# Narrow attention layers: causal masking moved from TensorE's mask products to GpSimd selects, and the second weighted sum behind the turns

**Trace summary.** How to read it: one execution, slowest core, us unless ns; L and a number is a source line. 1 busy time by engine, 2 the same in 40 slices (tenths; PEclk the granted TensorE clock), 3 DMA queues, 4 the chain that set the end, 5 groups by cost and what they waited for, 6 DMA issues and landing times.

```text
span 1466.8 us, 30541 instructions
## 1 busy us (share of the span) xinstructions
PE 1304.3 (89%) x9638; PEld 930.1 (63%) x9638; DVE 986.1 (67%) x3505; ACT 872.7 (59%) x1860; POOL 711.0 (48%) x968
## 2 busy tenths in 40 slices
PE   5998899999999778888887888859799999998998
PEld 2554457777777567777774455537577777776665
DVE  6567377667766689988985555523666667665566
ACT  3666556666666577877864666513566666664421
POOL 5442045555454399999983333041654444543300
PEclk9999999999999989999999999979899999999999
DMA  2007000000000200000000000052000000000000
GB/s 74 16 19 273 10 8 5 1 2 4 4 4 4 85 1 1 1 1 0 1 1 1 1 2 1 2 153 82 21 7 4 4 4 4 4 0 1 1 15 15
DMA packets 25758, 30.61 MB, mean 21 GB/s; under 512 B 4144, under 2 KB 21824, under 8 KB 25152
## 3 DMA queue, kind: packets, MB, share of 16 engines
q1 hardware_dynamic: 23056, 25.87, 5.5%
q0 software_dynamic: 1024, 2.10, 0.5%
q10 hardware_dynamic: 1584, 1.44, 0.4%
HBM read 24.29 MB, written 5.11 MB: 20 GB/s over the span
## 4 chain that ended last, share of the span: by engine, by line
PE 66%; DVE 13%; ACT 8%; issue 7%; POOL 4%; DMA 1%; DVEq 0%; ACTq 0%; SPq 0%; POOLq 0%
PE bank L1011 8%; PE bank L1046 8%; PE bank L1024 6%; PE bank L998 4%; PE bank L977 4%; DVE sb_both L2065 4%; PE bank L978 3%; PE bank L990 3%; PE bank L435 3%; PE bank L492 2%; ACT sb_KM L652 2%; ACT bank L1959 2%; PE bank L2582 2%; PE bank L2098 2%; PE bank L2099 2%
## 5 line engine op out<-in xcount | busy, mean ns | idle before, releaser
L1315 POOL TENSOR_TENSOR sb_both<-sb_both,sb_winv 128x512 f32<-128x512 f32 x256 | 261.0, 1041 | 321.6 <-DVE sb_winv L1227 321.6
L1117 ACT ACTIVATE sb_both<-sb_both,sb_wneg 128x256 f32<-128x256 f32 x512 | 253.0, 495 | 128.2 <-DVE sb_wneg L1221 128.2
L1991 POOL TENSOR_TENSOR sb_KM<-sb_OT 128x1024 f32<-128x1024 f32 x128 | 240.1, 1912 | 17.6 <-DVE sb_QT L2031 7.2
L1221 DVE CUSTOM_DVE_ANT_0 sb_both<-bank,sb_pen 128x256 f32<-128x256 f32 x512 | 182.1, 420 | 0.0
L1879 PE MATMUL bank<-sb_ident,sb_both 128*128 128x128 f32 x1024 | 137.8, 286 | 45.9 <-DVE sb_both L2065 23.6
L2065 DVE SCALAR_TENSOR_TENSOR sb_both<-sb_KM,sb_best,bank 128x1024 f32<-128x1024 f32 x128 | 158.6, 1273 | 14.4 <-ACT bank L1959 13.7
L1959 ACT ACTIVATE bank<-sb_KM 128x1024 f32<-128x1024 f32 x128 | 130.1, 1024 | 48.0 <-DVE sb_both L2065 32.7
L1879 PEld LDWEIGHTS bank<-sb_ident,sb_both 128*128 128x128 f32 x1024 | 119.4, 147 | 59.5 <-DVE sb_both L2065 33.0
L1024 PE MATMUL bank<-sb_ident,sb_both 128*128 128x128 f32 x1024 | 134.9, 275 | 16.8 <-DVE sb_QT L1234 14.4
L1024 PEld LDWEIGHTS bank<-sb_ident,sb_both 128*128 128x128 f32 x1024 | 118.8, 142 | 36.0 <-issue 22.3
L1011 PE MATMUL bank<-sb_KM 64*128 64x256 f32 x1024 | 130.1, 394 | 0.0
(11 more groups left out here) (319 smaller groups left out, 2543.8 us busy)
## 6 DMA issues: line engine op xcount, KB each, us to landing
sb_ctxT_in<-in_ctxT SPq DMA_DIRECT2D x24, 128.0 KB
routed_x<-sb_zrow SPq DMA_DIRECT2D x1, 1472.0 KB, 10.0
sb_W1ALL<-routed_x SPq DMA_DIRECT2D x5, 256.0 KB, 4.8
routed_out<-sb_both SPq DMA_DIRECT2D x5, 256.0 KB, 2.3
sb_XO<-in_ctx SPq DMA_DIRECT2D x8, 128.0 KB, 2.0
sb_WKQ<-in_WKQ SPq DMA_DIRECT2D x1, 1024.0 KB, 8.9
sb_F<-in_F SPq DMA_DIRECT2D x1, 1024.0 KB
sb_W1ALL<-in_ctxT SPq DMA_DIRECT2D x1, 1024.0 KB, 6.0
```

The costliest lines, as they stand in the source:

```text
L1117: last = act.activation(p, p, ACT.Exp, scale=-1.0, bias=wneg[:, t % 4, h, i:i + 1], accum_out=wsum[:, t % 4, h, i:i + 1])
L1221: dve.tensor_tensor_reduce(PRW[:, t % 4, h, i, :], s[:, h, i, :], mask, -1.0, BIG, ALU.add, ALU.min, wneg[:, t % 4, h, i:i + 1]).then_inc( ...
L1315: pool.tensor_tensor(p, p, winv[:, t % 4, :, i:i + 1].broadcast_to([P, 2, SEQ]), ALU.mult).then_inc(w_norm, 1)
L1991: pool.tensor_tensor(dst, s[:, h, 0, :].unsqueeze(2).broadcast_to([P, NK, NK]), s[:, h, 1, :].unsqueeze(1).broadcast_to([P, NK, NK]), ALU. ...
```

**Timings so far.**

- time, median of 3 runs: 1465.83 us (1464.59 to 1470.98)
- the profiled execution's own time: 1468.57 us
- its span: 1466.8 us, mean granted TensorE clock 0.966
- busy: TensorE products: 1304.3 us (89%)
- busy: VectorE: 986.1 us (67%)
- busy: ScalarE: 872.7 us (59%)
- busy: GpSimd: 711.0 us (48%)
- chain that ended last: PE 66%, DVE 13%, ACT 8%, issue 7%, POOL 4%

**Reference program.**

```python
def _L0_xattn_ref(Q, K, V):            # 16 heads, d_k = 8, S = 256
    ...
    scores = jnp.einsum('bhqd,bhkd->bhqk', q, k) * scale
    causal_mask = jnp.tril(jnp.ones((S, S), dtype=bool))
    scores = jnp.where(causal_mask, scores, jnp.finfo(scores.dtype).min)
    attn = jax.nn.softmax(scores, axis=-1)
    out = jnp.einsum('bhqk,bhkd->bhqd', attn, v)
    return out.transpose(0, 2, 1, 3).reshape(B, S, E)
...
x = x + _L0_xattn_ref(_layernorm(x, axis=-1), ctx_1024, ctx_1024)
x = x + _L0_ffn_ref(...)
x = x + _L1_xattn_ref(...)
x = x + _L1_ffn_ref(...)
x = x + _L2_xattn_ref(ctx_1024, _layernorm(x, axis=-1), ...)   # same mask, with Wq, bq, ... bo
...
```

**Patch.** In every batch but the last of each narrow layer the mask products leave the three turned rounds, and the exponentials then run on unmasked scores. GpSimd afterwards sets the probabilities above the diagonal to zero in place, by three affine selects per batch: one over the whole first round (16 blocks of 128 x 128) and one over the diagonal half of each of the two others (8 blocks of 128 x 128). The weighted sums of these batches wait for the selects instead of the exponentials. The last batch keeps its mask products. On TensorE the second weighted sum moves behind the turns of the next norm and of the queries, and on ScalarE the copy of its result behind the copies of those turns. In GpSimd's order the first two selects stand ahead of the key forms and the third one behind them. Four semaphores of the loads are used again elsewhere, with higher counts.

```diff
--- before.py
+++ after.py
@@ -195,6 +195,7 @@
         n_exp, n_av, n_ot, n_back = sem("n_exp"), sem("n_av"), sem("n_ot"), sem("n_back")
         n_inv, n_fin, n_out = sem("n_inv"), sem("n_fin"), sem("n_out")
         n_biased, n_added, n_added0 = sem("n_biased"), sem("n_added"), sem("n_added0")
+        n_keep, n_keep_rest = [sem("n_keep1"), sem("n_keep2")], sem("n_keep0")
         wq_ready = sem("wq_ready")
         w_scores, w_pen, w_neg, w_exp = sem("w_scores"), sem("w_pen"), sem("w_neg"), sem("w_exp")
         w_turn = sem("w_turn")
@@ -262,6 +263,7 @@
         S["routed_x"] = nc.dram_tensor("routed_x", [ROWS, D], F32).ap()
         S["routed_out"] = nc.dram_tensor("routed_out", [SLOTS * P, D], F32).ap()
         S["W1ALL"] = W1ALL
+        S["loaded"] = [x_in, x_rest_in, rowmask_in, const_in]
         ffn = feed_forward(nc, ctx, sb, sem, S, w)
         keys_all = ffn.WKQ[:].rearrange("p a b -> p (a b)")
         block = ctx.enter_context(nc.Block())
@@ -355,6 +357,24 @@
         def narrow_steps():
 
             return range(-1, BATCH)
+
+        def kept(A, b):
+
+            return (BATCH - 1) * A.number + b
+
+        def keep_causal(pool, A, b, half_):
+
+            pool.wait_ge(n_exp, 3 * A.g(b) + 2 + half_)
+            diag = narrow_slot(b, 1 + half_).rearrange("p r (s n) -> p (r s) n", s=2)[:, :, P:2 * P]
+            pool.affine_select(diag, diag, [[0, 8], [1, P]], ALU.is_ge, 0.0, base=0, channel_multiplier=-1)\
+                .then_inc(n_keep[half_], 1)
+
+        def keep_causal_rest(pool, A, b):
+
+            pool.wait_ge(n_exp, 3 * A.g(b) + 1)
+            diag = narrow_slot(b, 0).rearrange("p r (s n) -> p (r s) n", s=4)
+            pool.affine_select(diag, diag, [[0, 16], [1, P]], ALU.is_ge, 0.0, base=0, channel_multiplier=-1)\
+                .then_inc(n_keep_rest, 1)
 
         def score_banks(first):
 
@@ -464,7 +484,8 @@
                     ahead = b == BATCH - 1 and biased_kind
                     if ahead:
                         turn_heads(b - 1, bank[2])
-                    for r in range(4):
+                    masked = b == BATCH - 1
+                    for r in range(4 if masked else 0):
                         pe.matmul(bank[4 + r][:], triB[:, 0, :], identB[:].unsqueeze(1).broadcast_to([P, 4, P]),
                                   start=True, stop=False)
                     if ahead:
@@ -474,7 +495,8 @@
                             rows = slice(32 * r, 32 * r + 32)
                             last = pe.matmul(bank[4 + r][:, half_ * SEQ:(half_ + 1) * SEQ],
                                              KV[rows, b % 2, half_, P:2 * P],
-                                             QA[rows, 2 * half_:2 * half_ + 2, 0:P], start=False, stop=half_ == 1)
+                                             QA[rows, 2 * half_:2 * half_ + 2, 0:P],
+                                             start=not masked, stop=not masked or half_ == 1)
                 else:
                     if b < BATCH - 1:
                         pe.wait_ge(n_exp, 3 * A.g(b) + k)
@@ -487,18 +509,23 @@
                         else:
                             pe.wait_ge(ffn.scale_ready, 1)
                     half_ = k - 1
+                    masked = b == BATCH - 1
                     for r in range(4):
                         rows = slice(32 * r, 32 * r + 32)
-                        pe.matmul(bank[at + r][:], KV[rows, b % 2, half_, 0:P], QA[rows, 2 * half_:2 * half_ + 2, :],
-                                  start=True, stop=False)
-                    for r in range(4):
+                        last = pe.matmul(bank[at + r][:], KV[rows, b % 2, half_, 0:P],
+                                         QA[rows, 2 * half_:2 * half_ + 2, :], start=True, stop=not masked)
+                    for r in range(4 if masked else 0):
                         diag = bank[at + r][:].rearrange("p (s n) -> p s n", s=2)[:, :, P:2 * P]
                         last = pe.matmul(diag, triB[:, 0, :], identB[:].unsqueeze(1).broadcast_to([P, 2, P]),
                                          start=False, stop=True)
                 last.then_inc(n_st, 1)
 
             def weighted(b, half_):
-                pe.wait_ge(n_exp, 3 * A.g(b) + 2 + half_)
+                if b == BATCH - 1:
+                    pe.wait_ge(n_exp, 3 * A.g(b) + 2 + half_)
+                else:
+                    pe.wait_ge(n_keep_rest, kept(A, b) + 1)
+                    pe.wait_ge(n_keep[half_], kept(A, b) + 1)
                 if half_ == 0:
                     pe.wait_ge(n_vp, A.g(b) + 1)
                     if b + 1 < BATCH:
@@ -566,7 +593,6 @@
                     ffn.abs_total(pe)
                 if b >= 0:
                     weighted(b, 0)
-                    weighted(b, 1)
                 if m < BATCH:
                     turn_norm(m)
                 if m == BATCH and biased_kind:
@@ -574,6 +600,7 @@
                 if n < BATCH:
                     turn_queries(n)
                 if b >= 0:
+                    weighted(b, 1)
                     turn_back(b, 0)
                 if biased_kind and m < BATCH:
                     queries(m)
@@ -682,14 +709,15 @@
                     if b >= 0:
                         exps(b, k)
                 if b >= 0:
-                    for half_ in range(2):
-                        heads_out(b, half_)
+                    heads_out(b, 0)
                 if m < BATCH:
                     norm_out(m)
                 if m == BATCH and biased_kind:
                     turned_heads(m - 3, bank[2])
                 if n < BATCH:
                     queries_out(n)
+                if b >= 0:
+                    heads_out(b, 1)
                 if biased_kind and m < BATCH:
                     queries(m)
                 if b == 3 and not biased_kind:
@@ -913,8 +941,17 @@
                         own_parts(m)
                     else:
                         bias_residual(m)
+                    if 0 <= b:
+                        keep_causal_rest(pool, A, b)
+                        keep_causal(pool, A, b, 0)
                     key_forms(m)
+                    if 0 <= b:
+                        keep_causal(pool, A, b, 1)
                     own_values(m)
+                elif b < BATCH - 1:
+                    keep_causal_rest(pool, A, b)
+                    keep_causal(pool, A, b, 0)
+                    keep_causal(pool, A, b, 1)
                 if b >= 0 and not biased_kind:
                     add_heads(b)
 
@@ -1575,7 +1612,7 @@
     r_lg, r_pick, r_count = sem("r_lg"), sem("r_pick"), sem("r_count")
     r_step, r_place, r_scattered = sem("r_step"), sem("r_place"), sem("r_scattered")
     r_table, r_gate = sem("r_table"), sem("r_gate")
-    rows_in = [sem(f"rows_in{c}") for c in range(ROUTED_CHUNKS)]
+    rows_in, ROWS_IN = S["loaded"] + [sem("rows_in4"), sem("rows_in5")], (16, 16, 16, 64, 0, 0)
     w1_in = sem("w1_in")
     rows_turned, rowsT_ready = sem("rows_turned"), sem("rowsT_ready")
     r_up, r_hid, r_down, r_out = sem("r_up"), sem("r_hid"), sem("r_down"), sem("r_out")
@@ -2340,7 +2377,7 @@
     def turn_rows(pe, c):
 
         lo, hi = CHUNK * c, min(CHUNK * c + CHUNK, SLOTS)
-        pe.wait_ge(rows_in[c], 16)
+        pe.wait_ge(rows_in[c], ROWS_IN[c] + 16)
         if c >= 2:
             pe.wait_ge(rowsT_ready, c - 1)
         for s in range(lo, hi):
```

**Estimate beforehand.** A narrow layer's step was taken as bound by TensorE and what it waits for. Selects delaying the second sum, less the moved turns, gave 24 + 18 = 42 us plus a few: 1512 us, 8 in 10 between 1490 and 1562.

**Outcome.** New time over old: 1.027, so slower.

The changed kernel takes 1510.08 us (median of 4 runs, 1508.64 to 1512.55) against 1467.95 us of the kernel before in the same comparison: a ratio of 1.027, 95% interval 1.0249 to 1.0292. It is slower by 42 us, where 1512 us was forecast, in a range of 1490 to 1562. The profiled execution has a span of 1509.2 us and a mean granted TensorE clock of 0.961, against 1466.8 us and 0.966.

A forecast was written before the change was run, and what follows sets the result against it.

The forecast's parts named there:

- The cost of a select: On GpSimd, per step: one select over 2048 columns at 2.1 us and two over 1024 at 1.05 us each.
- The bound from a two-operand row: Upper bound for GpSimd's selects, from 1041 ns for 512 columns: 4.2 us per step more, 1560 us in all.
- Where the selects are queued: On GpSimd, 3.15 us of selects ahead of the key forms, 1.05 us behind: second weighted sum starts 4.5 us later.
- What lies behind the second sum: On TensorE, moving the turns ahead of the second sum gives back some 0.5 us (raw layer) and 1.5 us (biased).
- The removed masks are hidden: On TensorE, removing 1.03 us of first-round mask products per step, and about as much from the others, shortens no step.
- The sum: Steps grow by about 4 and 3 us, six per layer: 24 + 18 = 42 us, plus a few: 1512 us.
- emptier stretches: On TensorE, a few us added to the 42 us for stretches in which it is emptier.
- The strongest way to the other side: Selects cost next to nothing, second sum waits only for key forms, shorter rounds show: about 1458 us; chance of faster 0.06.

**Why the prediction was right.**

The main cause of the outcome is that the selects' 4.2 us per step stand on GpSimd in front of the weighted sums that TensorE runs, in 12 steps of the two narrow layers. With the same selects cut to 128 columns each, 0.29 us apiece, and everything else as in the changed kernel, the kernel took 0.9968 times the kernel before instead of 1.027 times. The selects' columns are thus worth 44 us (some 2 us of it by way of TensorE's clock, see below), more than the whole loss of 42 us.

- **The cost of a select.** Forecast from a one-operand GpSimd row of the kernel before (1043 ns for 1024 columns): 2.1 us for 2048 columns and 1.05 us for 1024. Measured 2.01 and 1.10 us. The choice of the row mattered: the key forms, also with one tensor operand but with per-partition scalars, take 0.55 us for 256 columns, 2.2 ns per column. The bound from a two-operand row (1041 ns for 512 columns) was twice that and was not needed. The Trainium skill, GPSIMD Engine Reference, section 4.1 Engine selection, says that one-input operations on this engine run at roughly line rate while two-input ones are about twice as slow as on VectorE. For one and two inputs the trace agrees, with 1.07 ns per column for the small select and 2.03 ns for the two-operand row; the key forms show that not every one-operand row is so fast, and GpSimd was not compared with VectorE.
- **Where the selects are queued.** Forecast: the third select, behind the key forms, ends 17.4 us into a step and the second weighted sum starts 4.5 us later than before. Measured in a step at full clock: the select ends at 107.60, 17.3 us after the step's start at 90.34, and the sum starts at 107.75, 17.4 us into the step against 12.9 before. The delay is 4.5 us.
- **What lies behind the second sum.** Forecast: moving the turns in front of it gives 0.5 us back in the raw layer and 1.5 us in the biased one, so that a step grows by about 4 and 3 us. The steps grew by 3.7 and 2.9 us, from 16.5 to 20.2 and from 18.8 to 21.7. With the old order of TensorE and ScalarE put back the kernel took 1.0421 times the kernel before, 22 us more than the changed kernel or 1.9 and 2.1 us per step. Of that the move itself is 0.7 and 1.3 us, by the steps in which the products behind the second sum ran at full speed (20.9 against 20.2 us, 23.6 against 22.3 us); where the eight turns took 1.76 us instead of 1.04, a raw step took 23.1 us. So the term was about right, and the rest is TensorE's clock, which the term did not hold. In the raw layer it can be read off directly: from the second sum's start to the next scores it went from 3.6 us (103.16 to 106.7, which is a step of 16.48 us after 90.24) to 2.8 us (107.75 to 110.55).
- **The removed masks are hidden.** Forecast: they shorten no step, so they have no term in the sum. With the mask products gone and no selects at all the kernel took 1456.98 us, 12 us less than before, so the gain is real. In the changed kernel none of it shows, because the sums no longer wait for the exponentials but for GpSimd.
- **The sum.** 24 us in the raw and 18 us in the biased layer, plus a few. The steps of the profiled executions give 22.2 and 17.7 us, 39.9 of 42.4 us. Another 3.0 us were there before the first select ran and belong to no term of the forecast, so that 1512 came within 2 us of 1510.08 is in part luck.
- **TensorE's clock.** A few us were allowed for emptier stretches; with the first sum's wait filled by 14 filler products the full steps of both layers together were 1.8 us shorter, though that kernel's whole time was not (1.0318 times the kernel before). The trace of the changed kernel shows the lower clock in some of its steps and not in others. Two steps of the raw layer, with the columns start and end, length, busy time with counts of PE, PEld, DVE, ACT and POOL, granted clock, DMA share and GB/s:

```profile
86.70:106.90 20.20, 14.19 (x150) 7.18 (x150) 10.50 (x26) 11.17 (x11) 11.43 (x27) 1.00 0.05 15
106.90:128.40 21.50, 16.23 (x150) 8.63 (x150) 10.50 (x26) 12.11 (x14) 12.14 (x27) 0.86 0.05 13
```

  The granted clock of the 5 us from 123.6 on was 0.50, 1.2 GHz, behind an idle wait of 3.3 us, and that step took 21.5 us instead of 20.2, of which the next one, with 19.9 us, made good a part; the other step has a wait of the same length and kept the full clock. The Trainium skill, TensorE: Matmul & The Clock Gate, Part 1, puts it as "the default state is throttled, and activity releases the throttle"; the trace agrees in the step that fell, and why the other kept its clock no run here shows.
- **The strongest way to the other side** was that the selects cost next to nothing and the shorter rounds show, with about 1458 us. The kernel whose selects were cut to 128 columns, 0.9 us a step, is nearly that case, and its ratio of 0.9968 on 1467.95 us is 1463 us. The mechanism held; the condition did not, since the selects cost what the one-operand row says.

What the prediction did not see: with the third select queued ahead of the key forms, where the second sum no longer waits for it, the kernel took 1.0256 times the kernel before, almost as long as the changed kernel. TensorE's clock fell behind the waits for the first two selects (0.93 granted over the raw layer's steps, 0.51 in the stretch of the turns of one of them), and eight turns took up to 1.87 us instead of 1.04. The one raw step of that kernel that kept the full clock took 18.5 us, those behind it 20.2 and 20.1 us. With 9 filler products in that wait, whose result is overwritten, the move paid in every step: 1.0144 times the kernel before, 18.5 us per raw step. Of the 3.7 us by which a raw step of the changed kernel is longer, 1.7 us are thus the place of the third select and 2.0 us the first two; the forecast took the end of the third select, which has the other two ahead of it in the queue, and did not split them.

**What to carry to other kernels.**

Work that is taken from the busiest engine has to be paid where it lands: before moving it, put its time into the queue of the new engine in program order and read off when the consumer is released, because an engine that is busy half of the time can still have no slack in front of a given wait. Queue such work ahead of whatever on that engine is wanted later. When a change of order that should help shows nothing, look at the granted clock behind the waits before dropping it: here what TensorE ran behind its waits went at half the clock and ate the gain.

**What the hardware showed that was not expected.**

- The gain of a better order was hidden by the clock: the same move of one select was worth 0.14% without, and 1.26% (18 us) together with nine filler products of 2.1 us in all.
- Filling the wait helped only where the second sum did not wait for a select as well: in the changed kernel itself, with 14 products, it gave no gain (1.0318 against 1.0270).
- In the profiled executions of all six kernels that contain selects, the second group of score products, at 15.8 us, took 2.09 us, and in the two without any it took 1.14 us, although no select runs before 38 us and the program up to there is the same. The first group, at 11.4 us, took 2.09 us in all eight. The granted clock of that stretch is written as 1.00 in both kinds. In the changed kernel the groups at 15.8 and 20.2 us and the mask products behind them are together 2.9 us longer than before, which is nearly all of the 3.0 us by which it is behind at its first full step. Whether it is chance is open: each kernel has one profiled execution, and the trace shows no cause. The group in the changed kernel and in the kernel before:

```profile
15.82 2.09 PE L455 MATMUL bank<-sb_QT,sb_outT 32*128 32x512 f32 x8 [1.32 <-DVE sb_VP L792]
```

```profile
15.75 1.14 PE L435 MATMUL bank<-sb_QT,sb_outT 32*128 32x512 f32 x8 [1.32 <-DVE sb_VP L764]
```
